# A graph attention layer on eight cores: the orders of the queues of five engines changed, and which iterations TensorE transposes

**Profiler page.** How to read it: one execution, slowest core, us unless ns; L and a number is a source line. 1 busy time by engine, 2 the same in 40 slices (tenths; PEclk the granted TensorE clock), 3 DMA queues, 4 the chain that set the end, 5 groups by cost and what they waited for, 6 DMA issues and landing times.

```text
span 258.6 us, 5409 instructions; the slowest of 8 cores (251.5 to 258.6 us)
## 1 busy us (share of the span) xinstructions
PE 231.6 (90%) x1860; PEld 184.7 (71%) x1860; DVE 188.7 (73%) x356; ACT 165.6 (64%) x624; POOL 119.1 (46%) x139
## 2 busy tenths in 40 slices
PE   6899998589899996975999999699999999988980
PEld 5678776378787875754788877578787878766860
DVE  2649899667756729669593936989696949999852
ACT  3668999829692936519468480937576755949322
POOL 1130738834428183944527446492627279102012
PEclk9999999979999999995899999799999999999996
DMA  6999340897374525483455352434456515220204
GB/s 155 296 313 309 87 104 3 177 263 171 86 139 105 113 75 111 115 193 90 166 122 174 81 136 59 113 107 103 145 124 208 158 32 106 56 81 6 78 3 164
DMA packets 27964, 33.14 MB, mean 128 GB/s; under 512 B 3232, under 2 KB 19616, under 8 KB 27936
## 3 DMA queue, kind: packets, MB, share of 16 engines
q1 hardware_dynamic: 27648, 32.26, 48.1%
q10 hardware_dynamic: 288, 0.52, 0.5%
HBM read 13.90 MB, written 4.19 MB: 70 GB/s over the span
## 4 chain that ended last, share of the span: by engine, by line
PE 34%; DVE 19%; issue 13%; POOL 10%; DMA 9%; ACT 9%; SPq 5%; ACTq 1%; DVEq 0%; POOLq 0%
PE kq_bank L839 14%; PE pT_bank L839 10%; DVE probs L627 8%; ACT probs L493 4%; SPq L267 4%; POOL probs L366 4%; DMA adj_in<-adj 4%; POOL rows L374 3%; DVE turned_probs L655 3%; PE scores L839 2%; PE oy_bank L932 2%; DMA probsT<-xT 2%; DMA x_raw<-xT 2%; PE scores L899 2%; DVE neg_max L636 2%
## 5 line engine op out<-in xcount | busy, mean ns | idle before, releaser
L493 ACT ACTIVATE probs<-probs,neg_max 128x128 f32<-128x128 f32 x256 | 99.2, 392 | 44.1 <-DVE neg_max L636 44.0
L366 POOL TENSOR_TENSOR probs<-probs,inv_sum 128x512 f32<-128x512 f32 x56 | 59.2, 1071 | 50.4 <-DVE inv_sum L648 50.4
L655 DVE STREAM_TRANSPOSE turned_probs<-probs 128x512 f32<-128x512 f32 x56 | 39.0, 698 | 34.9 <-POOL probs L366 31.9
L493 ACT ACTIVATION_READ_ACCUMULATOR probs<-probs,neg_max 128x1 f32 x256 | 48.8, 190 | 0.0
L627 DVE TENSOR_TENSOR probs<-scores,mask_add 128x512 f32<-128x512 f32 x64 | 46.2, 721 | 0.6 <-PE scores L899 0.6
L636 DVE TENSOR_REDUCE neg_max<-probs 128x4 f32<-128x512 f32 x64 | 43.9, 686 | 2.2
L839 PE MATMUL kq_bank<-xT_hi,wq_hi 128*128 128x512 f32 x60 | 25.4, 424 | 9.0 <-ACT k_all L465 9.0
L839 PE MATMUL kq_bank<-xT_hi,wk_hi 128*128 128x512 f32 x64 | 27.2, 426 | 2.0 <-DVE xT_lo L609 2.0
L839 PE MATMUL kq_bank<-xT_lo,wk_hi 128*128 128x512 f32 x64 | 25.3, 395 | 0.0
L839 PE MATMUL kq_bank<-xT_hi,wk_lo 128*128 128x512 f32 x64 | 25.0, 391 | 0.0
L839 PE MATMUL pT_bank<-wv_hi,xT_hi 128*128 128x512 f32 x64 | 24.9, 389 | 0.0
(11 more groups left out here) (119 smaller groups left out, 429.4 us busy)
## 6 DMA issues: line engine op xcount, KB each, us to landing
probsT<-turned_probs SPq DMA_DIRECT2D x112, 128.0 KB, 2.7
rows<-x SPq DMA_DIRECT2D x16, 256.0 KB, 4.0
result<-rows SPq DMA_DIRECT2D x14, 256.0 KB, 2.0
x_raw<-xT SPq DMA_DIRECT2D x8, 256.0 KB, 5.1
probsT<-xT SPq DMA_DIRECT2D x4, 256.0 KB, 5.9
adj_in<-adj SPq DMA_DIRECT2D x16, 64.0 KB, 4.9
probs<-Wv SPq DMA_DIRECT2D x4, 256.0 KB, 7.2
rows<-xT SPq DMA_DIRECT2D x4, 256.0 KB, 7.4
```

What stands on the lines that cost most here:

```text
L366: nc.gpsimd.tensor_tensor(probs[two][:, heads(i), :], probs[two][:, heads(i), :], inv_sum[:, two, heads(i)].unsqueeze(2).broadcast_to([P, ...
L493: last = nc.scalar.activation(probs[two][:, h, :], probs[two][:, h, :], ACT.Exp, bias=neg_max[:, two, h:h + 1], accum_out=exp_sum[:, two, ...
L655: nc.vector.transpose(turned_probs[:, half, :, i % 2, :, :].rearrange("p b j c -> p j b c"), probs[u % 2][:, heads(i), :].rearrange("p j ( ...
```

**Starting point.**

- median of 3 runs: 261.01 us (259.67 to 261.23)
- profiled execution, its own time: 260.36 us
- its span, slowest core: 258.6 us
- spans of the 8 cores: 251.5 to 258.6 us
- granted TensorE clock, mean of each core: 0.963 to 0.988
- busy on the slowest core: PE: 231.6 us (90%)
- DVE, ACT, POOL: 188.7, 165.6, 119.1 us
- HBM traffic: 70 GB/s over the span

**Computes.**

```python
q = heads(x @ Wq + bq); k = heads(x @ Wk + bk); v = heads(x @ Wv + bv)
scores = jnp.einsum('bhqd,bhkd->bhqk', q, k) * (1.0 / math.sqrt(32))
scores = jnp.where(mask[:, None] == 0, -jnp.inf, scores)
attn = jax.nn.softmax(scores, axis=-1)
out = jnp.einsum('bhqk,bhkd->bhqd', attn, v)          # heads merged to 512 columns
x = _layernorm(x + out @ Wo + bo, axis=-1)
```

**Patch.**

- TensorE: the V projections of batches 4 to 7 are put into slot A of iterations 2, 3, 4 and 5, one in each (before: none, one, two, one). Q of iterations 3 to 5 is projected into a bank of its own (one of the two V banks). In iterations 3 to 5 K of u+1 comes ahead of the scores of u, and the product of probabilities and V follows two iterations behind (u-2), up to iteration 5, which does two of them.
- Iteration 14 goes the way of all earlier ones (GpSimd normalises, VectorE turns, DMA moves); only iteration 15 is transposed by TensorE. Its mask is made in plain order and its K is kept in plain order; before, scores of 14 and 15 were masked with a strided access.
- ScalarE: K of u+1 is evicted ahead of the exponentials of u instead of after the first quarter; Q of u+1 ahead of the last quarter instead of after it.
- SyncE: adjacency, rows and the slot A store come first, the loads of x between the two halves of the turned probabilities, the slot B store last.
- GpSimd: normalising comes ahead of masks and of the bias adds; four more masks are made.
- The queue of VectorE and TensorE behind iteration 14 is reordered.

```diff
-    FIRST_T = LAST - 1
+    FIRST_T = LAST
@@ v_batch
             if u < 2:
                 b = 2 * u + slot
+            elif u <= KC + 1:
+                b = u + 2 if slot == A else NB
             elif r == 0:
...
-            return b if KC <= b < NB or u < 2 else None
+            return b if b < NB else None
@@ qk_bank
-            return oy_bank if (u, which) == (0, Q) else kq_bank
+            if which == Q and u == 0:
+                return oy_bank
+            return pT_bank[B] if which == Q and 2 < u <= KC + 1 else kq_bank
@@ SyncE
             for u in range(1, NU):
+                if u >= KC and u + 4 < NB:
+                    load_adj(u + 4)
+                if 2 < u < FINAL - 1:
+                    load_rows(u + 1)
+                if o_batch(u - 1, A) is not None:
+                    store(o_batch(u - 1, A))
                 if u <= FIRST_T:
                     move_blocks(u - 1, 0)
+                for g, c in splits_x(u - 1):
+                    if c < 2:
+                        load_x(g, c + 2)
+                    elif g + 1 < NG:
+                        load_x(g + 1, c - 2)
+                if u <= FIRST_T:
                     move_blocks(u - 1, 1)
                 if u == 2:
                     for b in range(GB):
                         load_rows(b)
                     load_x(2, 0)
                     load_x(2, 1)
-                if u >= KC and u + 4 < NB:
-                    load_adj(u + 4)
-                for b in o_batches(u - 1):
-                    store(b)
-                for g, c in splits_x(u - 1):
-                    if c < 2:
-                        load_x(g, c + 2)
-                    elif g + 1 < NG:
-                        load_x(g + 1, c - 2)
-                if 2 < u < FINAL - 1:
-                    load_rows(u + 1)
-                elif u == FINAL:
+                if o_batch(u - 1, B) is not None:
+                    store(o_batch(u - 1, B))
+                if u == FINAL:
@@ GpSimd
+            def plain_mask(i):
+                if i == 0:
+                    pool.wait_ge(masked, GB * (NU - KC))
+                nc.gpsimd.tensor_scalar(mask_add[:, NG % 2, i, :], adj_in[:, i, :], 0.0, MASKED,
                                         ALU.is_equal, ALU.mult).then_inc(mask_ready, 1)
...
             for u in range(1, LAST):
-                if o_batch(u - 1, B) is not None:
-                    inverse_deviation(o_batch(u - 1, B))
                 for g, c in splits_x(u - 1):
                     xT_low(g, c)
...
                 if u < FIRST_T:
                     normalise(u, 0)
-                if u >= KC and u + 4 < NB:
-                    mask(u + 4)
-                for b in o_batches(u + 1) if u < FIRST_T else ():
-                    add_bo(b)
+                if o_batch(u - 1, B) is not None:
+                    inverse_deviation(o_batch(u - 1, B))
                 if u < FIRST_T:
                     normalise(u, 1)
...
                 if u < FIRST_T:
                     normalise(u, 2)
...
+                if u < FIRST_T:
                     normalise(u, 3)
+                for b in o_batches(u + 1) if u < LAST - 1 else ():
+                    add_bo(b)
...
+                if u >= KC and u + 4 < NB:
+                    mask(u + 4)
+                if u == FINAL:
+                    for i in range(GB):
+                        plain_mask(i)
@@ ScalarE
             for u in range(2, LAST):
-                if u > 2:
+                if u > KC + 1:
                     oT_high(u - 2)
+                k_out(u + 1)
                 exps(u, 0)
-                k_out(u + 1)
                 exps(u, 1)
+                if u <= KC + 1:
+                    oT_high(u - 2)
                 evict_v(u, A)
-                if u == 2:
-                    oT_high(0)
                 exps(u, 2)
+                q_out(u + 1)
                 exps(u, 3)
-                q_out(u + 1)
...
             exps(LAST, 0)
-            probsT_out(LAST - 1, 0)
-            probsT_out(LAST - 1, 1)
             exps(LAST, 1)
-            probsT_out(LAST - 1, 2)
-            probsT_out(LAST - 1, 3)
+            exps(LAST, 2)
             oT_high(LAST - 1)
-            exps(LAST, 2)
             exps(LAST, 3)
@@ VectorE, behind iteration 14
-            normalise(LAST - 1, 0)
-            normalise(LAST - 1, 1)
-            result_of(LAST - 2, B)
-            residual_of(LAST - 1, B)
-            normalise(LAST - 1, 2)
-            normalise(LAST - 1, 3)
-            result_of(LAST - 1, A)
             oT_low(LAST - 2)
             masked_scores(LAST, 0)
             maxima(LAST, 0)
             masked_scores(LAST, 1)
+            turn(LAST - 1, 3)
+            masked_scores(LAST, 2)
+            masked_scores(LAST, 3)
             maxima(LAST, 1)
+            maxima(LAST, 2)
+            maxima(LAST, 3)
...
@@ TensorE
             for u in range(1, LAST):
-                scores_of(u)
-                k_of(u + 1)
+                if 2 < u <= KC + 1:
+                    k_of(u + 1)
+                    scores_of(u)
+                else:
+                    scores_of(u)
+                    k_of(u + 1)
+                if 1 < u <= KC + 1:
+                    attention_out(u - 2)
                 fill(u, A)
-                if u == 2:
-                    attention_out(0)
                 q_of(u + 1)
                 fill(u, B)
-                if u > 1:
+                if u > KC:
                     attention_out(u - 1)
             scores_of(LAST)
             pe.wait_ge(q_ready, NU)
             output_projection(FINAL - 1)
-            probs_transposed(LAST - 1, 0)
-            probs_transposed(LAST - 1, 1)
             pe.wait_ge(o_lo_ready, LAST - 1)
             output_projection(FINAL, None, (0, 1))
-            probs_transposed(LAST - 1, 2)
-            probs_transposed(LAST - 1, 3)
-            attention_out(LAST - 1)
             pe.wait_ge(masked, GB * NU)
             for b in range(FINAL + 1, NB):
                 output_projection(b, None, (0, 1))
+            attention_out(LAST - 1)
             for b in range(FINAL, NB):
                 output_projection(b, None, (2,))
```

More of the change, by code:

```diff
@@ L360, in mask @@
                                         adj_in[:, i, :].rearrange("p (r b) -> p b r", r=BLK), 0.0, MASKED,
+                                        ALU.is_equal, ALU.mult).then_inc(mask_ready, 1)
+            def plain_mask(i):
+                if i == 0:
+                    pool.wait_ge(masked, GB * (NU - KC))
+                nc.gpsimd.tensor_scalar(mask_add[:, NG % 2, i, :], adj_in[:, i, :], 0.0, MASKED,
                                         ALU.is_equal, ALU.mult).then_inc(mask_ready, 1)
@@ L412, in _ @@
             for u in range(1, LAST):
-                if o_batch(u - 1, B) is not None:
-                    inverse_deviation(o_batch(u - 1, B))
                 for g, c in splits_x(u - 1):
                     xT_low(g, c)
+                if u == 1:
+                    mask(GB)
                 if u == 2:
@@ L419, in _ @@
                     w_low(O, 1)
[L420 to L423, removed]
                 if u < FIRST_T:
                     normalise(u, 0)
-                if u >= KC and u + 4 < NB:
-                    mask(u + 4)
-                for b in o_batches(u + 1) if u < FIRST_T else ():
-                    add_bo(b)
-                if u == 2:
-                    w_low(O, 2)
+                if o_batch(u - 1, B) is not None:
+                    inverse_deviation(o_batch(u - 1, B))
                 if u < FIRST_T:
@@ L434, in _ @@
                 if u == 2:
-                    w_low(O, 3)
+                    w_low(O, 2)
                 if o_batch(u, A) is not None:
@@ L439, in _ @@
                     normalise(u, 2)
+                if u == 2:
+                    w_low(O, 3)
+                if u < FIRST_T:
                     normalise(u, 3)
+                for b in o_batches(u + 1) if u < LAST - 1 else ():
+                    add_bo(b)
+                if u == 2:
+                    mask(GB + 1)
+                    mask(GB + 2)
+                if u == 3:
+                    mask(GB + 3)
+                if u >= KC and u + 4 < NB:
[3 more added lines that the diff above has]
+                        plain_mask(i)
                 if u == FINAL + 1:
@@ L464, in k_out @@
                 upto(act, scores_done, u - 1)
-                nc.scalar.activation(k_all[:, u % 2, :].rearrange("p (i b r) -> p i b r", i=GB, r=BLK),
-                                     kq_bank[:].rearrange("p (i r b) -> p i b r", i=GB, r=BLK),
-                                     ACT.Identity, bias=bias(K, c)).then_inc(k_ready, 1)
+                to, of = k_all[:, u % 2, :], kq_bank[:]
+                if u < FIRST_T:
+                    to = to.rearrange("p (i b r) -> p i b r", i=GB, r=BLK)
+                    of = of.rearrange("p (i r b) -> p i b r", i=GB, r=BLK)
```

(33 more changed lines are left out.)

**Forecast.** TensorE was taken to bound the kernel. Of 17 to 18 us of idle time and clock loss 10 would go, plus 2 us net at the end: 261.0 less 12 gives 249.0 us, range 243 to 256.

**Effect.** The kernel now needs 8.0% less time.

The kernel after takes 239.88 us (median), against 261.12 us for the kernel before on the same chip: ratio 0.920, 95% interval 0.915 to 0.925. That is faster than the lower end of the predicted range. The spans of its eight cores lie between 236.4 and 237.9 us; before they lay between 251.5 and 258.6 us.

What follows compares the result with a forecast made beforehand.

Steps and rivals of the forecast that it cites:

- TensorE bounds the kernel, and where it is fully busy nothing can be saved: From 172 to 212 us TensorE is busy 40.00 of 40.00 us; there an order of other queues can save nothing.
- What can go is TensorE's idle time and the clock it costs, 12.7 + 5 = 17.7 us: Waits on K's eviction (9.0 us) and moved probabilities (3.7 us), plus 5 us of lower clock after idle time.
- Only 10 of them go, since loads and VectorE's 80% occupation set new limits: Of the 17 to 18 us of idle time and clock loss, 10 were expected to go.
- The slowest of eight cores counts, so less is won: Given, beside loads and VectorE's occupation, as a reason why only 10 of 17 to 18 us go; no size of its own.
- K's eviction ahead of the exponentials removes most of its 9.0 us wait: TensorE's 9.0 us wait on K's eviction: most should go, with x also loaded ahead of stores that hold it up.
- x loaded ahead of stores: Stores hold up the x load; loading x first helps remove most of the 9.0 us wait on K's eviction.
- The V projection and older products fill the hole of iteration 2: The 3.7 us wait falls in iteration 2; V projection from iteration 4 and older probabilities' products, only moved work, fill it.
- The end gains 2 us, 3 us of it from faster masked scores: At the end, eight masked scores at about 0.7 instead of 1.11 us save some 3 us; net gain 2 us.
- the late product of iteration 14: At the end, this product comes late and its eviction is exposed for an estimated 2 us.

**Why the prediction went the right way and fell short.**

The main cause of the gain of 21 us is the order of SyncE's and GpSimd's queues. Put into the kernel before alone, the two orders gave 0.956 of the time, about 12 us; with them put back in the kernel after, it took 252.9 instead of 239.9 us, 13 us more (14 by the ratios). The second part, 5 to 6 us, is the new placement of V, of Q and of the products in iterations 2 to 5. ScalarE's order is worth 1.2 to 1.6 us there once the feeds are early, and 1.4 us come from the end.

- **TensorE bounds the kernel, and where it is fully busy nothing can be saved: right.** Iterations 11 to 14 took 53.1 us before and 53.1 us after. Such a stage can lose, though: with ScalarE's order alone changed, or with the two feeding orders put back in the kernel after, it took 54.4 to 57.0 us on every core.
- **What can go is TensorE's idle time and the clock it costs, 12.7 + 5 = 17.7 us: right in kind, a little low.** Over iterations 2 to 10 idle time was 13.4 us and fell to 0.25 us; the same matmuls took 6.7 us less busy time, because the clock no longer fell. The two make 19.9 us, less 0.6 us by which this core reached iteration 2 later: 19.3 us.
- **Only 10 of them go, since loads and VectorE's 80% occupation set new limits: wrong, and this is the step that failed.** In its place 19.3 us went: all but 0.25 us of the idle time, and the slow clock with it. No new limit showed. In iterations 6 to 10 of the kernel after VectorE is busy for 56.35 of 66.28 us, 85%, and TensorE waits for nothing. The stage from 172 to 212 us of the kernel before, with VectorE at 80% and TensorE at 100%, had shown already that such an occupation need not hold TensorE up. The 19.3 us and the 1.4 us of the end are the 20.7 us by which the slowest core's span fell.
- **The slowest of eight cores counts, so less is won: wrong in sign.** Its waits on K's eviction and on the moved probabilities summed to 12.7 us at a span of 258.6 us; the fastest core had 6.0 and 3.8 us at 251.5 us. With the stalls gone the slowest core won 20.7 us, the fastest 14.4 us.
- **K's eviction ahead of the exponentials removes most of its 9.0 us wait: the wait went, the time did not.** With ScalarE's order alone changed the kernel took 0.998 of the time (0.995 to 1.002), and TensorE's wait on the moved probabilities rose from 3.7 to 11.9 us. With the orders of SyncE and GpSimd alone changed and K still evicted late, its wait fell to 0.6 us and the time with it. The prediction did name x loaded ahead of stores, and SyncE's order alone gave 0.973. It did not see GpSimd's part, some 6 us between two normalises, and GpSimd's order alone gave 0.965.
- **The V projection and older products fill the hole of iteration 2: borne out as a whole.** Iterations 2 to 5 took 46.5 instead of 53.0 us, and with the new orders of SyncE and GpSimd alone they stayed at 53.7 us. No run moved the V projection or the products alone.
- **The end gains 2 us, 3 us of it from faster masked scores: near in size, 1.4 us measured, but not by this sum.** A masked score takes about 0.67 us in plain order instead of 1.06 to 1.10 us, as forecast, but only the four of iteration 15 lie in the end; those of iteration 14 fell in a stage where TensorE was busy throughout and saved nothing. VectorE lets TensorE go 6.6 us after the start of the last scores instead of 11.2 us, also because maxima and other work of VectorE moved behind the masked scores. What follows took 25.5 instead of 22.2 us, with an exposed wait of 1.6 us for the late product of iteration 14 (2 us forecast). TensorE's idle time there was 9.6 us before and 10.0 us after; its busy time fell by 1.8 us, with the 16 transposes of iteration 14 gone. That the total came near the forecast is luck in part.

Two late feeds made the stalls of iterations 6 to 10, and both stand in queues that are worked off in order. GpSimd put a mask and bias adds ahead of normalises. And an x load stood behind a store that waited for a finished row: what the load itself waits for was there at about 104.0 us, the store was issued at 107.59 us and the load at 107.99 us. The Trainium skill, "DMA: Bandwidth & Descriptors", section "Anatomy of one DMA — SWDGE (gpsimd) path", says that the DMA engines do not wait on semaphores and that such a wait is done by the issuing sequencer before the transfer; by that, one wait holds every later transfer of the queue, and the trace agrees with the 4 us for which the load was held. The Trainium skill, "TensorE: Matmul & The Clock Gate", section "Architectural detail: the array is 16× 32×32, not 1× 128×128", calls the queues of ScalarE, VectorE and GpSimd strictly first in, first out; the trace agrees in the eviction of the product, which was done at 108.15 us: it starts at 114.03 us, right behind the x part for which ScalarE waited 6.49 us, until 113.40 us.

What stays open: the 5 to 6 us of iterations 2 to 5 were not divided between the even placement of V, the bank of its own for Q and the lag of two iterations, as no run changed one of them alone. Nor was GpSimd's part divided between the mask, the bias adds and the inverse deviation that moved behind the first normalise.

**What to carry to other kernels.**

A wait names the instruction that showed the lateness, not its cause: moving K's eviction removed 9.0 us of wait and left the time within noise (0.998, interval 0.995 to 1.002). Follow the chain back to the queue in which something not yet needed (a mask of a later group, a bias add, a store) stands ahead of what the bounding engine needs next, and order each queue by that. When idle time of the bounding engine is to go, do not discount it by the occupation of another engine alone (VectorE at 85% held nothing up here), add what the clock gives back, and look whether the slowest core is slow by its stalls: here it won the most.

**What the runs showed of the hardware that was not expected.**

The clock added half as much again to the stalls: 13.2 us of idle time went, and 6.7 us of slower matmuls with it. Around the longest stall of the kernel before:

```profile
100.00:112.00 12.00, 10.62 (x100) 8.54 (x101) 9.31 (x21) 6.64 (x30) 9.34 (x12) 1.00 0.48 98
112.00:119.00 7.00, 2.96 (x14) 2.10 (x12) 4.95 (x9) 3.46 (x12) 0.94 (x1) 0.89 0.51 146
119.00:124.40 5.40, 5.38 (x13) 4.22 (x14) 4.34 (x11) 5.07 (x25) 3.63 (x5) 0.51 0.61 158
124.40:128.00 3.60, 3.60 (x45) 2.79 (x43) 1.44 (x4) 1.21 (x2) 2.13 (x3) 1.00 0.65 219
```

TensorE had been idle for 4.07 us; then its granted clock was 0.51, the lower level of 1.2 GHz, for 5.4 us, and matmuls of 512 columns started 0.43 us apart instead of 0.23 us. The Trainium skill, "TensorE: Matmul & The Clock Gate", section "HAM oscillation — how this bites in real kernels", tells of waits between bursts of matmuls after which the next burst starts at the lower clock, and the trace agrees. Not every wait had this cost: in the kernel before the clock stayed at 1.00 behind a wait of 2.10 us at 99.3 us, but after one of 2.27 us at 161.6 us it was 0.51 from 165.2 us on for 3.4 us. The length of a wait alone does not tell which it will be: with the feeding orders put back in the kernel after, one of 1.63 us at 162.8 us was followed by the lower level from 165.5 us on. With SyncE's order alone changed, TensorE was idle for 2.0 us of iterations 6 to 10, and the granted clock stayed at 1.00:

```profile
93.82:162.65 68.83, 66.83 (x565) 53.46 (x561) 57.85 (x107) 45.52 (x183) 42.36 (x48) 1.00 0.51 132
```
